# Ternary halves in the key stage, residual transfers re-queued, and two normalisations inside the last stage, in an eight-core RWKV layer

**Profiler page.** How to read it: one execution, slowest core, us unless ns; L and a number is a source line. 1 busy time by engine, 2 the same in 40 slices (tenths; PEclk the granted TensorE clock), 3 DMA queues, 4 the chain that set the end, 5 groups by cost and what they waited for, 6 DMA issues and landing times.

```text
span 1131.3 us, 19210 instructions; the slowest of 8 cores (1126.4 to 1131.3 us)
## 1 busy us (share of the span) xinstructions
PE 993.3 (88%) x6374; PEld 651.5 (58%) x6374; DVE 612.3 (54%) x935; ACT 426.0 (38%) x783; POOL 104.0 (9%) x209
## 2 busy tenths in 40 slices
PE   7488829999999999929999998999999996699990
PEld 4254506666666666616656565666666664366660
DVE  0779791111115535316688879222444457767987
ACT  3569772335311111101235587611111122466341
POOL 2450001000000000200013000000000000000000
PEclk9789859999999999969999999999999998699995
DMA  9862119999957998898379723696858641200213
GB/s 222 199 163 63 51 38 180 210 235 265 219 85 168 190 212 155 154 209 274 120 166 208 130 72 70 149 210 141 188 114 192 114 96 59 75 1 1 101 76 125
DMA packets 52080, 161.18 MB, mean 142 GB/s; under 512 B 5776, under 2 KB 16144, under 8 KB 51984
## 3 DMA queue, kind: packets, MB, share of 16 engines
q0 software_dynamic: 17280, 62.92, 32.6%
q1 hardware_dynamic: 31248, 80.13, 24.1%
q10 hardware_dynamic: 3456, 16.91, 4.4%
HBM read 197.56 MB, written 21.10 MB: 193 GB/s over the span
## 4 chain that ended last, share of the span: by engine, by line
PE 61%; DVE 13%; issue 9%; DMA 8%; ACT 7%; DVEq 1%; ACTq 0%; SPq 0%; POOL 0%; POOLq 0%
PE ps L549 57%; DVE M L837 3%; DMA ffst<-wt_ffn 3%; DMA X<-xB 2%; ACT aT L678 2%; ACT aT L613 2%; DMA xa<-xB 2%; PE ps L492 2%; PE ps L487 1%; DVE X L812 1%; DVE Xh L933 1%; DVE x4b L812 1%; DMA wts<-w_t 1%; ACT Xh L685 1%; DVE S L877 1%
## 5 line engine op out<-in xcount | busy, mean ns | idle before, releaser
L549 PE MATMUL ps<-M,wsl 128*128 128x342 bf16 (+1 forms) x2304 | 339.7, 309 | 23.5 <-DVE M L837 22.5
L549 PEld LDWEIGHTS ps<-M,wsl 128*128 128x128 bf16 x2304 | 225.8, 98 | 137.2 <-issue 28.7
L549 PE MATMUL ps<-mb,wsl 128*128 128x342 bf16 (+2 forms) x1536 | 229.9, 312 | 28.3 <-DVE X L897 22.0
L549 PE MATMUL ps<-Xh,wsl 128*128 128x342 bf16 (+1 forms) x1536 | 223.6, 308 | 0.0
L549 PEld LDWEIGHTS ps<-mb,wsl 128*128 128x128 bf16 x1536 | 150.7, 98 | 107.8 <-issue 30.8
L549 PEld LDWEIGHTS ps<-Xh,wsl 128*128 128x128 bf16 x1536 | 149.7, 97 | 74.2 <-issue 0.8
L635 ACT ACTIVATE r_t<-ps 128x342 f32<-128x342 f32 (+2 forms) x96 | 43.5, 453 | 262.7 <-PE ps L549 258.4
L848 DVE TENSOR_TENSOR tmp<-ps,s_t 128x342 f32<-128x342 f32 (+1 forms) x48 | 24.6, 512 | 190.9 <-PE ps L549 166.3
L549 PE MATMUL ps<-Xh,w 128*128 128x342 bf16 (+1 forms) x768 | 115.6, 312 | 9.5 <-ACT Xh L685 9.5
L549 PEld LDWEIGHTS ps<-Xh,w 128*128 128x128 fp8e4 x768 | 75.8, 99 | 49.1 <-issue 12.3
L613 ACT ACTIVATE aT<-xa,vec,c1mug 128x342 f32<-128x342 f32 (+1 forms) x144 | 84.9, 661 | 31.8 <-DVE M L837 19.7
(11 more groups left out here) (92 smaller groups left out, 763.8 us busy)
## 6 DMA issues: line engine op xcount, KB each, us to landing
ffst<-wt_ffn SPq DMA_DIRECT2D x64, 512.0 KB, 10.1
sx<-xB SPq DMA_DIRECT2D x24, 344.0 KB, 8.0
xa<-xB SPq DMA_DIRECT2D x24, 344.0 KB, 3.4
X<-xB SPq DMA_DIRECT2D x12, 688.0 KB, 12.9
x1s<-X ACTq DMA_DIRECT2D x12, 688.0 KB, 10.2
xp<-x1s SPq DMA_DIRECT2D x48, 172.0 KB, 4.1
wsl<-wt_r POOLq DMA_DIRECT2D x16, 512.0 KB, 10.2
wsl<-wt_k POOLq DMA_DIRECT2D x16, 512.0 KB, 10.3
```

The source lines that it names most:

```text
L549: mm = e.matmul(bank(key)[:, lo:W], lhs[:, k, :], rhs, start=(k == 0), stop=(k == CH - 1))
```

**Timings so far.**

- time, median of 3 (lowest to highest): 1134.39 us (1132.1 to 1135.6)
- the profiled execution's own time, and its span: 1132.81 us, 1131.3 us
- spans of the eight cores: 1126.4 to 1131.3 us
- mean granted clock of the cores: 0.937 to 0.943
- busy in the span: TensorE, VectorE, ScalarE: 993.3, 612.3, 426.0 us
- VectorE busy from 990 to 1110 us (windows, added): 95.8 us
- TensorE's waits after 560 us at the statistics matmuls (line 502): 21.6 us in 4 waits, longest 9.3 us
- out-projection weights issued from 455 to 535 us: time to landing: 5.7 / 22.3 / 41.5 us (least, median, most)
- share of busy DMA time, 470 to 530 us: 0.98 to 1.06 in each window of 5 us
- one matmul with an x of 342 columns (128 x 128 bf16), from busy time: 339.7 us / 2304 = 0.147 us

**Computes.**

```python
h = _layernorm(x, ln1_g, ln1_b); hp = _shift(h)
xr, xk, xv = (mu * h + (1.0 - mu) * hp for mu in (tm_mu_r, tm_mu_k, tm_mu_v))
r = jax.nn.sigmoid(xr @ tm_Wr); k = xk @ tm_Wk; v = xv @ tm_Wv
ek = jnp.exp(tm_u + k)
wkv = ek * v / (ek + 1e-08)
x1 = x + (r * wkv) @ tm_Wout
h2 = _layernorm(x1, ln2_g, ln2_b); h2p = _shift(h2)
xr2, xk2 = (mu * h2 + (1.0 - mu) * h2p for mu in (cm_mu_r, cm_mu_k))
r2 = jax.nn.sigmoid(xr2 @ cm_Wr)
k2 = jnp.square(jax.nn.relu(xk2 @ cm_Wk))
y = _layernorm(x + x1 + r2 * (k2 @ cm_Wv))
# linear layer with ternary weights
scale = jnp.mean(jnp.abs(weight))
w_t = jnp.clip(jnp.round(weight / (scale + 1e-10)), -1.0, 1.0)
out = _layernorm(y + y @ (w_t * scale).T + bias)
```

**Patch.**

- `FF1` goes from 24 to 16. The v stage converts 16 ternary halves instead of 24, one behind each eviction; of the other 16, eight stand in the key stage (ck) where the last eight stood, and eight behind all of VectorE's `lerp2`, before the first cv eviction. These 16 go through two buffers.
- The residual load of block 0 leaves SyncE's queue, where it stood behind the ternary loads and stores, and is issued by ScalarE behind its last r eviction. The loads of the blocks 1 and 2 wait for unit (o, 11) of the block before, not (o, 8). The stores of x1 are issued together at the end of a block, not after each fourth slice.
- Normalisation 7 moves from the last cv units into the last stage, with its statistics behind unit (cv, 15, 2). Normalisations 6 and 8 to 10 are cut into parts and placed anew; the second half of normalisation 9 goes into block 2 of f8, and half of normalisation 10 behind the last fold.
- The f8 evictions go through a ring of 8 rows (`f8t`) in place of 4, and the gates of the last three cr slices are kept by slice. ScalarE's squares of the f8 stage run four slices behind its evictions.

```diff
@@ -19,7 +19,7 @@
 XP = 344
 EARLY = 7
 TAIL = 3
-FF1 = 24
+FF1 = 16
 C_SHIFT = float(-math.log(float(np.float32(1e-8))))
 EPS_LN = 1e-5
 FFN_EPS = 1e-10
@@ -166,6 +166,7 @@
     XIN = RS + 6 * 1376
     xa = at("xa", [128, 4, 2, XP], F32, XIN)
     xp = at("xp", [128, 5, XP], F32, XIN)
+    f8t = at("f8t", [128, 8, XP], F32, XIN)
     ffst = at("ffst", [128, 2, 1024], F32, XIN)
     ffsc = at("ffsc", [128, 1024], FP8, XIN + 8192)
     w_t = at("w_t", [128, 2, 1024], FP8, XIN + 9216)
@@ -258,6 +259,9 @@
             return 16 * (8 + t // 4 + 1)
         return 16 * (8 + FF1 // 4 + (t - FF1) // 2 + 1)
 
+    def cr_gate(s, b):
+        return b if s < SL - TAIL else s - SL + TAIL
+
     def bank(key):
         return ps[U[key] % 6]
 
@@ -366,8 +370,8 @@
                 tern_load(t + 4)
         tern_load(FF1)
         tern_load(FF1 + 1)
-        for b in range(3):
-            e.wait_ge(s_mm, U[("o", 8, b - 1) if b else ("r", 15, 2)] + 1)
+        for b in (1, 2):
+            e.wait_ge(s_mm, U[("o", 11, b - 1)] + 1)
             for g in range(4):
                 e.dma_start(out=X[:, b, 4 * g + 1:4 * g + 5, :],
                             in_=xB[b, :, 4 * g:4 * g + 4, :]).then_inc(s_xo[b][g], 16)
@@ -570,13 +574,13 @@
                 ln_stats(5)
             if key == ("cr", SL - TAIL + 1, 1):
                 ln_stats(6)
-            if key == ("cr", SL - TAIL + 1, 2):
+            if key == ("cv", SL - 1, 2):
                 ln_stats(7)
-            if key == ("f8", 3, 0):
+            if key == ("f8", 4, 0):
                 ln_stats(8)
-            if key == ("f8", 3, 1):
+            if key == ("f8", 9, 1):
                 ln_stats(9)
-            if key == ("f8", 3, 2):
+            if key == ("f8", 9, 2):
                 ln_stats(10)
         ln_stats(11)
 
@@ -588,17 +592,24 @@
                 e.wait_ge(s_st1, 2 * (q - 1))
             e.activation(sqt[:, q % 2, :, 0:343], sx[:, g, :, 0:343], AF.Square).then_inc(s_sq1, 1)
 
-        def math(n):
+        def math_mean(n):
             c0, c1_ = ln_cols(n)
-            a, bt = al[:, n % 2, c0:c1_], be[:, n % 2, c0:c1_]
             wait_sum(e, n)
             if n >= 2:
                 e.wait_ge(s_z, z_count(n - 2))
-            e.activation(bt, ps[P_SUM][:, c0:c1_], AF.Square).then_inc(s_msq, 1)
+            e.activation(be[:, n % 2, c0:c1_], ps[P_SUM][:, c0:c1_], AF.Square).then_inc(s_msq, 1)
+
+        def math_rstd(n):
+            c0, c1_ = ln_cols(n)
+            a = al[:, n % 2, c0:c1_]
             e.wait_ge(s_var, n + 1)
             e.activation(a, a, AF.Ln, bias=_f32(EPS_LN)).then_inc(s_ln, 1)
             e.wait_ge(s_ln, n + 1)
             e.activation(a, a, AF.Exp, bias=_f32(0.0), scale=_f32(-0.5)).then_inc(s_rs, 1)
+
+        def math(n):
+            math_mean(n)
+            math_rstd(n)
 
         def scaled1(n, g):
             q = 8 * n + g
@@ -620,18 +631,22 @@
             e.wait_ge(s_mm, U[key] + 1)
             if w in ("r", "k") and s >= 1:
                 e.wait_ge(s_ed, EV[("v", s - 1, b)])
-            if w == "cr" and s >= 1:
+            if w == "cr" and 1 <= s < SL - TAIL:
                 e.wait_ge(s_ed, EV[("cv", s - 1, b)])
+            elif w == "cr" and s:
+                e.wait_ge(s_ed, EV[("cv", s, b - 1) if b else ("cv", SL - TAIL - 1, s - SL + TAIL)])
             if w == "k":
                 e.activation(s_t[:, b, lo:W], bank(key)[:, lo:W], AF.Sigmoid,
                              bias=ush[:, s:s + 1]).then_inc(s_ea, 1)
             elif w == "f8":
                 i = 16 * b + s
-                if i >= 4:
-                    e.wait_ge(s_x5, i - 3)
-                e.activation(aT[:, i % 4, lo:W], bank(key)[:, lo:W], AF.Identity,
+                if i >= 8:
+                    e.wait_ge(s_x5, i - 7)
+                e.activation(f8t[:, i % 8, lo:W], bank(key)[:, lo:W], AF.Identity,
                              bias=vec[:, V_FB, s:s + 1], scale=scale_t[:, 0:1]).then_inc(s_ea, 1)
-            elif w in ("r", "cr"):
+            elif w == "cr":
+                e.activation(r_t[:, cr_gate(s, b), lo:W], bank(key)[:, lo:W], AF.Sigmoid).then_inc(s_ea, 1)
+            elif w == "r":
                 e.activation(r_t[:, b, lo:W], bank(key)[:, lo:W], AF.Sigmoid).then_inc(s_ea, 1)
             else:
                 i = U[key] - U[("ck", 0, 0)]
@@ -723,13 +738,16 @@
                         if h < 32:
                             absum(h)
                             h += 1
+                if (w, s) == ("r", SL - 1):
+                    for g in range(4):
+                        e.dma_start(out=X[:, 0, 4 * g + 1:4 * g + 5, :],
+                                    in_=xB[0, :, 4 * g:4 * g + 4, :]).then_inc(s_xo[0][g], 16)
         for b in range(3):
             for s in range(SL):
                 if s % 2:
                     p = s // 2
                     square(3 + b, p, X[:, b, 2 * p + 1:2 * p + 3, 1 + lo_of("o", b):343], ("o", s, b))
-                if s % 4 == 3:
-                    g = s // 4
+                for g in range(4 if s == SL - 1 else 0):
                     e.dma_start(out=x1s[b, :, 4 * g:4 * g + 4, :],
                                 in_=X[:, b, 4 * g + 1:4 * g + 5, :]).then_inc(s_x1s[b][g], 16)
                 if b and s == 4:
@@ -767,44 +785,62 @@
         for b in range(3):
             for s in range(SL - TAIL, SL):
                 evict("cr", s, b)
-                if s % 2 == 0:
-                    square3(b, s - 1)
-                if b >= 1 and s == SL - TAIL + 1:
-                    math(5 + b)
-                if b == 2:
-                    for k in range(4 * (s - SL + TAIL), 4 * (s - SL + TAIL + 1)):
-                        x3(0, k)
-            square3(b, SL - 1)
-        for k in range(4 * TAIL, 16):
+                if b == 0 and s % 2 == 0:
+                    square3(0, s - 1)
+                if b == 1 and s == SL - 2:
+                    math(6)
+                    square3(1, s - 1)
+            if b == 0:
+                square3(0, SL - 1)
+        for k in range(8):
             x3(0, k)
+        square3(1, SL - 1)
+        for k in range(8, 16):
+            x3(0, k)
+        square3(2, SL - 3)
+        square3(2, SL - 1)
 
         def square5(b, s):
             lo = lo_of("f8", b)
             square(9 + b, s // 2, x4(b, s - 1, 2)[:, :, 1 + lo:343], ("f8", s, b))
 
-        for b in range(3):
-            for s in range(SL):
-                evict("f8", s, b)
-                if s % 2:
-                    square5(b, s)
-                if s == 4:
-                    math(8 + b)
-                if b == 0:
-                    for k in (2 * s % 16, 2 * s % 16 + 1):
-                        x3(1 if s < 8 else 2, k)
+        math_mean(7)
+        for i in range(48 + 4):
+            if i < 48:
+                evict("f8", i % 16, i // 16)
+            if i >= 4 and (i - 4) % 2:
+                square5((i - 4) // 16, (i - 4) % 16)
+            if i == 1:
+                math_rstd(7)
+            if i in (6, 26, 42):
+                math_mean({6: 8, 26: 9, 42: 10}[i])
+            if i in (8, 27, 43):
+                math_rstd({8: 8, 27: 9, 43: 10}[i])
+            if 4 <= i < 12:
+                x3(1, 2 * i - 8)
+                x3(1, 2 * i - 7)
+            if 18 <= i < 26:
+                x3(2, 2 * i - 36)
+                x3(2, 2 * i - 35)
         math(11)
 
     def vector_prog(e):
-        def math(n):
+        def math_var(n):
             c0, c1_ = ln_cols(n)
-            a, bt = al[:, n % 2, c0:c1_], be[:, n % 2, c0:c1_]
             wait_sq(e, n)
             e.wait_ge(s_msq, n + 1)
-            e.scalar_tensor_tensor(a, bt, -1.0, ps[P_SQ][:, c0:c1_], ALU.mult,
-                                   ALU.add).then_inc(s_var, 1)
+            e.scalar_tensor_tensor(al[:, n % 2, c0:c1_], be[:, n % 2, c0:c1_], -1.0,
+                                   ps[P_SQ][:, c0:c1_], ALU.mult, ALU.add).then_inc(s_var, 1)
+
+        def math_shift(n):
+            c0, c1_ = ln_cols(n)
             e.wait_ge(s_rs, n + 1)
-            e.scalar_tensor_tensor(bt, ps[P_SUM][:, c0:c1_], -1.0, a, ALU.mult,
-                                   ALU.mult).then_inc(s_ab, 1)
+            e.scalar_tensor_tensor(be[:, n % 2, c0:c1_], ps[P_SUM][:, c0:c1_], -1.0,
+                                   al[:, n % 2, c0:c1_], ALU.mult, ALU.mult).then_inc(s_ab, 1)
+
+        def math(n):
+            math_var(n)
+            math_shift(n)
 
         def scale_rows(n, src, size):
             c0, c1_ = ln_cols(n)
@@ -950,7 +986,8 @@
                 preadd(0)
             e.wait_ge(s_mm, U[key] + 1)
             e.wait_ge(s_ea, EV[("cr", s, b)])
-            e.tensor_mul(tmp[:, i % 2, lo:W], bank(key)[:, lo:W], r_t[:, b, lo:W]).then_inc(s_t1, 1)
+            e.tensor_mul(tmp[:, i % 2, lo:W], bank(key)[:, lo:W],
+                         r_t[:, cr_gate(s, b), lo:W]).then_inc(s_t1, 1)
             if i + 1 < len(CVS):
                 preadd(i + 1)
             e.wait_ge(s_pre, i + 1)
```

(49 more changed lines are left out.)

**Predicted.** TensorE was taken to set the pace where the change acts; 1134.4 - 15 (out-projection start) - 19 (cv end) + 6 (last stage) + 2 (late halves) = 1108 us, range 1098 to 1121.

**Outcome.** The kernel now needs 0.67% less time.

| | before | after |
|---|---|---|
| median of the runs beside each other | 1134.81 us (1132.1 to 1135.6) | 1127.17 us (1124.63 to 1128.65) |
| ratio, 95% interval | | 0.9933 [0.9913, 0.9954] |
| spans of the eight cores in the profiled execution | 1126.4 to 1131.3 us | 1111.5 to 1127.1 us |
| median core | 1130.4 us | 1116.7 us |

The kernel is 7.6 us faster, not 26. A second thing shows in the spans: the cores, which were within 5 us of each other, are now 15.6 us apart, and the slowest sets the time. The profiled execution is the most uneven of the five: its slowest core is 10.4 us above its median core, against 3.8 to 7.6 us in the other four, and 0.9 to 5.2 us in the executions of the kernel before in which neither die was slowed; its median core, 1116.7 us, is also the lowest of the five (the others have 1118.0 to 1121.7 us).

A forecast was written before the change was run, and what follows sets the result against it.

The forecast's parts named there:

- Start of the out-projection: First o units: the residual load issued earlier removes most of TensorE's 22.00 us idle before the first eviction; gain 15 us.
- short waits for weights: Start of the out-projection: eleven late o weights land slower than TensorE wants them, giving back 8 us of the 22.
- End of cv: From 940 to 990 us: 24 us lost to waits for sums and a low clock; moving normalisation 7 gains 19 us.
- The one new wait: End of cv: TensorE waits about 5 us at the statistics behind (cv, 15, 2), whose square ScalarE makes after eight copies.
- Last stage: f8 units and end: VectorE takes over normalisation 7, starts late and lags at the end; cost 6 us.
- the passes and the lag: End of last stage: VectorE lags, with four normalisation 10 passes before the last mathematics; part of the 6 us charged.
- Late ternary halves: Just before the first cv eviction: eight halves through two buffers may hold it and loads queued behind; cost 2 us.

**Why the prediction was wrong.**

It forecast 1108 us in a range of 1098 to 1121 us; the kernel took 1127.2 us against 1134.8 us. The direction was right, the size was not. The sum was -15 us at the start of the out-projection, -19 us at the end of cv, +6 us in and behind the last stage and +2 us for the late ternary halves. The step that failed is the last of these terms: the late halves cost 14.5 us and more, not 2. Term by term, on the median core of the profiled execution:

- **Start of the out-projection: gain of 15 us forecast, 19.9 us measured** (from 60.6 to 40.7 us for the first block of o units). The mechanism was right: with the residual load issued at 458 us, not 485, TensorE's wait of 22 us for it is gone, and what is left are short waits for weights, 2.9 us in the median of this block, where 8 us was charged. What freed the load was read only in part. Put back into SyncE's queue, it leaves just as early, at 457.5 us, and the kernel takes 1126.5 us, no difference: the eight halves that left the v stage did it.
- **End of cv: gain of 19 us forecast, 20.5 us measured** (from 117.4 to 96.9 us over the last cr and cv units and two f8 blocks). The one new wait, at the statistics behind the last cv unit, was put at 5 us and is 3.5 us.
- **Last stage: cost of 6 us forecast, 9.1 us measured.** TensorE runs the last f8 block in 38.4 us in both kernels; the cost is all behind its last unit. The four passes of normalisation 10 behind the last fold cost 3.8 us (cut to 8 columns, they gave that back). VectorE's lag ahead of it costs 5.3 us; by the trace, though no run tests it, it is the other four passes of the same normalisation, which now stand behind the last f8 unit too, 6.4 us long (in the kernel before, 1 us of them did). The prediction named both, the passes and the lag, and put them too low.
- **Late ternary halves: 2 us forecast, 14.5 us measured on the median core and 19.8 us on the slowest.** This is the step that failed: "Eight ternary halves just before the first cv eviction, through two buffers, may hold it and the loads queued behind them: 2 us." The mechanism named was the one that acted, and the size was wrong; no row stands behind the 2 us. In the kernel before the loads of the ternary halves landed in 4.0 to 5.4 us from 600 to 760 us on its slowest core, and in 3.8 to 7.8 us over all cores; at their new place the slowest of each core took 18.4 to 22.4 us, and VectorE waits for them between the halves. There they run beside the first x4 loads (rows of x for the cv evictions), which add to it: with these put behind the halves it is 10.0 to 14.4 us. The weight loads of cr and cv run there too, but their share was not measured.
- **Two small losses were not in the sum**: 2.1 us in the rest of the out-projection and 1.6 us in the key stage. Their causes stay open.
- **The cores drew apart, which was not in the sum either.** These terms give -13.1 us on the median core, and the median core did go from 1130.4 to 1116.7 us. But the slowest core was 0.9 us above the median before and is 10.4 us above it now, 5.3 us of that in the wait at cr alone and 3.3 us in the first o block. The wait at cr is 11.3 to 17.8 us over the cores, while the old wait for the residual load, which ended with a DMA as well, was 21.0 to 22.4 us; why the new one differs more was not found. The profiled execution shows the most of it: in the other four of the changed kernel the slowest core is 3.8 to 7.6 us above the median core, and the median core stands at 1118.0 to 1121.7 us.

The main cause of the small gain is thus the place of the last eight ternary halves, between the last lerp (VectorE's mixing of neighbouring rows) and the first cv eviction. With these eight halves alone put back into the v stage, where they were, the wait is gone on all eight cores and the kernel takes 1116.5 us, 10.7 us less than with the whole change. It does not reach 1108 us, because in the v stage the same halves lengthen the first block of the out-projection by 9.6 us, in which TensorE waits for weights. Nor is there room among the lerps of the key stage: with all 16 late halves there the kernel takes 1134.9 us, 24 us of it new in the key stage, where VectorE feeds TensorE. And moving the x4 loads behind the halves changes nothing: the halves end 9.2 us earlier, the x4 loads land later, and the time is 1127.4 us. The first cv eviction needs the halves done (its x1 rows are loaded into the same bytes of SBUF) and both the x4 and the x1 loads landed.

On the move of the residual load from one queue to another, the Trainium skill, page "DMA: Bandwidth & Descriptors", section "Issuing engines are not separate DMA queues", says that transfers started by ScalarE, SyncE or GpSimd run on the same 16 DMA engines and interleave. By that, moving a load from one issuing engine to another gains only what it waited for in the first one's order. The runs agree: with 16 halves in the v stage the residual load gained nothing by the move. With 24, which held SyncE until 485 us, the first o block took 50.3 us with the load in ScalarE's queue and 60.6 us in the kernel before, which differs from that run in some other places as well.

The share of the rest of the change is shown as well: with the normalisations, their f8 ring and the cr gates alone put back the kernel takes 1138.1 us, 11 us more than the changed kernel and 0.3% more than the kernel before. The gain comes from the rework of the last norms (-20.5 and +9.1 us in the stretches above); moving the halves to behind the last lerp undoes what it gives at the out-projection.

**What to carry to other kernels.**

Work that is moved to fill an idle stretch of an engine takes its transfers with it: price its loads by the traffic of the new place, and look for what stands behind it in the same queue and in the same bytes of SBUF. Where each place that was tried for a piece of work costs something (here 9.6, 14.5 and 24 us), the cheapest of them is the best known, and that need not be where the engine has most idle time. On eight cores a wait costs what it costs the slowest core; read it on all cores and look at more than one execution, not at one core alone.

**What the runs showed of the hardware.**

- A ternary load of half a megabyte (512 KB) landed in 3.8 to 7.8 us over the cores of the kernel before, from 600 to 760 us, and in up to 22.4 us in the changed kernel, where 2.1 MB of x4 loads had been issued within 3 us beside weight loads; with the x4 loads moved behind the ternary loads, in 14.4 us at most.
- From 465 to 504 us of the changed kernel (core 6) every window of 1.5 us shows the DMA engines busy for over 90% of the time, and they moved between 164 and 274 GB/s in them. The busy share alone does not tell how fast a load lands.
- The same wait differed by 6.6 us between cores that run the same program on data of the same shape (41.0 to 47.6 us for the stretch of the first twelve cr and cv units), while the key stage agreed within 1.1 us and the stretch over the end of cv and two f8 blocks within 0.1 us.
